# A fused attention and expert kernel: the order of V's turn and of two tile loads, and unit 0 in column groups

## The diff under test

SyncE issues the turn of unit 3's V and of unit 2's attention ahead of the loads of tiles 14 and 15, and the load of tile 13 ahead of the turns of tiles 10 and 11. Unit 0 is projected on 384 columns (three tiles), the first 8 and then the last 8 feature chunks, and then on the last 128 columns. The matmuls without a result, now 8 of 256 columns on constants, stand after the transposes of tile 1. In ScalarE's program a tile's root stands ahead of the copies of transposed tokens. The steps of the tiles are set anew.

```diff
-LN_STEPS = {(1, 10): (4, 0), (1, 11): (4, 1), (2, 1): (5, 0), (2, 2): (5, 1),
-            (2, 4): (6, 0), (2, 5): (6, 1), (2, 7): (7, 0), (2, 8): (7, 1)}
+LN_STEPS = {(1, 8): (4, 0), (1, 9): (4, 1), (2, 0): (5, 0), (2, 1): (5, 1),
+            (2, 3): (6, 0), (2, 4): (6, 1), (2, 6): (7, 0), (2, 7): (7, 1)}
-X_FIRST = {(1, 5): 4, (1, 9): 5, (2, 0): 6, (2, 1): 7, (2, 3): 8, (2, 6): 9,
-           (3, 0): 10, (3, 4): 11, (4, 0): 12, (4, 4): 13, (5, 0): 14, (5, 4): 15}
-X_SECOND = {(1, 6): 4, (1, 10): 5, (2, 0): 6, (2, 2): 7, (2, 5): 8, (2, 7): 9,
-            (3, 1): 10, (3, 5): 11, (4, 1): 12, (4, 5): 13, (5, 1): 14, (5, 5): 15}
-X_NORM = {(1, 8): 4, (1, 11): 5, (2, 2): 6, (2, 4): 7, (2, 7): 8, (2, 11): 9,
-          (3, 3): 10, (3, 7): 11, (4, 3): 12, (4, 7): 13, (5, 3): 14, (5, 7): 15}
+X_FIRST = {(1, 4): 4, (1, 8): 5, (2, 0): 6, (2, 1): 7, (2, 4): 8, (2, 6): 9,
+           (3, 0): 10, (3, 4): 11, (4, 0): 12, (4, 6): 13, (5, 0): 14, (5, 2): 15}
+X_SECOND = {(1, 4): 4, (1, 8): 5, (2, 0): 6, (2, 2): 7, (2, 5): 8, (2, 7): 9,
+            (3, 1): 10, (3, 5): 11, (4, 1): 12, (4, 7): 13, (5, 0): 14, (5, 3): 15}
+X_NORM = {(1, 6): 4, (1, 11): 5, (2, 2): 6, (2, 4): 7, (2, 7): 8, (2, 11): 9,
+          (3, 3): 10, (3, 7): 11, (4, 3): 12, (4, 9): 13, (5, 2): 14, (5, 5): 15}
...
             turn_att(1)
+            load_x(13)
             turn_tokens(10)
             turn_tokens(11)
-            for t in range(13, NT):
-                load_x(t)
             turn_v(3)
             turn_att(2)
+            load_x(14)
+            load_x(15)
             turn_tokens(12)
...
             def project_first():
-                e.wait_ge(xt_copied, 6)
+                e.wait_ge(xt_copied, 5)
                 e.wait_ge(ld_w[0][0], 16)
                 for m in range(3):
                     for c in range(8):
-                        part(bank(qkv_bank(m)), m, c, 0, 512)
-                e.wait_ge(xt_copied, 8)
+                        part(bank(qkv_bank(m)), m, c, 0, 384)
+                token_transposes(6)
+                token_transposes(7)
+                e.wait_ge(xt_copied, 6)
                 e.wait_ge(ld_w[1][0], 16)
                 for m in range(3):
                     for c in range(8, NCH):
-                        ins = part(bank(qkv_bank(m)), m, c, 0, 512)
+                        part(bank(qkv_bank(m)), m, c, 0, 384)
+                e.wait_ge(xt_copied, 8)
+                for m in range(3):
+                    for c in range(NCH):
+                        ins = part(bank(qkv_bank(m)), m, c, 0, 128, 384)
                     ins.then_inc(qkv_done)
...
-            for g in range(6):
+            for g in range(4):
                 token_transposes(g)
-            for j in range(6):
-                e.matmul(bank(0), sid, xln[:, 0:512], start=True, stop=True)
-            token_transposes(6)
-            token_transposes(7)
+            for j in range(8):
+                e.matmul(bank(0, 256), sid, cbuf[:, 0:512].bitcast(BF16),
+                         start=True, stop=True)
+            token_transposes(4)
+            token_transposes(5)
             project_first()
...
-            for t in range(3):
+            for t in range(4):
                 copy_tokens(2 * t)
-                x_root(t + 1)
-                x_half(t + 1)
-                if t == 2:
-                    copy_tokens(6)
+                if t < 3:
+                    x_root(t + 1)
                 copy_tokens(2 * t + 1)
-            copy_tokens(7)
+                if t < 3:
+                    x_half(t + 1)
...
+                    if (i, k) in X_ROOT:
+                        x_root(X_ROOT[i, k])
                     if (i, k) in LN_STEPS:
                         t, f = LN_STEPS[i, k]
                         copy_tokens(2 * t + f)
-                    if (i, k) in X_ROOT:
-                        x_root(X_ROOT[i, k])
```

More of the change, by code:

```diff
@@ L73 @@
 STEPS_LAST = 12
-LN_STEPS = {(1, 10): (4, 0), (1, 11): (4, 1), (2, 1): (5, 0), (2, 2): (5, 1),
-            (2, 4): (6, 0), (2, 5): (6, 1), (2, 7): (7, 0), (2, 8): (7, 1)}
-X_FIRST = {(1, 5): 4, (1, 9): 5, (2, 0): 6, (2, 1): 7, (2, 3): 8, (2, 6): 9,
-           (3, 0): 10, (3, 4): 11, (4, 0): 12, (4, 4): 13, (5, 0): 14, (5, 4): 15}
-X_SECOND = {(1, 6): 4, (1, 10): 5, (2, 0): 6, (2, 2): 7, (2, 5): 8, (2, 7): 9,
-            (3, 1): 10, (3, 5): 11, (4, 1): 12, (4, 5): 13, (5, 1): 14, (5, 5): 15}
-X_NORM = {(1, 8): 4, (1, 11): 5, (2, 2): 6, (2, 4): 7, (2, 7): 8, (2, 11): 9,
-          (3, 3): 10, (3, 7): 11, (4, 3): 12, (4, 7): 13, (5, 3): 14, (5, 7): 15}
[L86 to L89, removed]
+LN_STEPS = {(1, 8): (4, 0), (1, 9): (4, 1), (2, 0): (5, 0), (2, 1): (5, 1),
[6 more added lines that the diff above has]
+          (3, 3): 10, (3, 7): 11, (4, 3): 12, (4, 9): 13, (5, 2): 14, (5, 5): 15}
+X_ROOT = {(1, 5): 4, (1, 10): 5, (2, 1): 6, (2, 4): 7, (2, 7): 8, (2, 9): 9,
+          (3, 2): 10, (3, 6): 11, (4, 2): 12, (4, 8): 13, (5, 1): 14, (5, 4): 15}
+X_HALF = {(1, 6): 4, (1, 11): 5, (2, 2): 6, (2, 5): 7, (2, 8): 8, (2, 11): 9,
+          (3, 3): 10, (3, 7): 11, (4, 3): 12, (4, 9): 13, (5, 2): 14, (5, 5): 15}
 def done_at(i, k):
```

## What the kernel has to compute

```python
def attn(x, w_qkv, w_out):                 # x: 8 x 2048 x 2048, 16 heads of 128
    q, k, v = split(x @ w_qkv)             # per head
    scores = where(causal, (q / sqrt(128)) @ k.T, -1e10)
    return (softmax(scores) @ v) @ w_out

def ffn(x, weight, lora_A, lora_B, router_w):
    base = x @ weight.T
    w = top 2 of 8 of softmax(x @ router_w.T), normalised, others 0
    return base + 2.0 * sum_e w[e] * ((x @ lora_A[e].T) @ lora_B[e])

x = x + layernorm(attn(layernorm(x)))
x = x + layernorm(ffn(layernorm(x)))
```

## The kernel as it stood

| what | value |
|---|---|
| median of 3 runs | 1447.53 us (1446.64 to 1449.78) |
| profiled execution, its own time | 1448.69 us |
| span of its slowest core | 1447.2 us (cores 1440.6 to 1447.2) |
| TensorE busy | 1388.3 us, 96% |
| VectorE busy | 568.7 us, 39% |
| ScalarE busy | 528.1 us, 36% |
| TensorE's share of the chain that ended last | 91% |

### Its profile

The page is one execution under the profiler, slowest core; times in us unless marked ns, Lnnn a source line. Parts: engine busy times, 40 slices in busy tenths (PEclk is TensorE's granted clock), DMA queues, the critical chain, the costliest instruction groups (busy, mean ns, idle before and its releaser), DMA issues.

```text
span 1447.2 us, 26090 instructions; the slowest of 8 cores (1440.6 to 1447.2 us)
## 1 busy us (share of the span) xinstructions
PE 1388.3 (96%) x8427; PEld 727.7 (50%) x8586; DVE 568.7 (39%) x1299; ACT 528.1 (36%) x901; POOL 161.9 (11%) x321
## 2 busy tenths in 40 slices
PE   4879999999999999999999999999999999999997
PEld 2545555555555555555555554554444444444443
DVE  4664223232232322222332323314353447566664
ACT  4544533534534434345335343452122122122222
POOL 1110111111111111111111112211000000000000
PEclk9999999999999999999999999999999999999999
DMA  9993915415325145155153247869942263234332
GB/s 196 241 203 70 103 24 66 47 35 59 37 49 63 23 59 63 19 67 59 23 63 44 42 59 96 115 112 169 191 104 71 87 103 88 88 103 116 89 103 88
DMA packets 188018, 124.37 MB, mean 86 GB/s; under 512 B 123376, under 2 KB 173168, under 8 KB 185968
## 3 DMA queue, kind: packets, MB, share of 16 engines
q1 hardware_dynamic: 135200, 79.66, 25.0%
q0 software_dynamic: 52688, 43.03, 23.4%
HBM read 119.67 MB, written 16.78 MB: 94 GB/s over the span
## 4 chain that ended last, share of the span: by engine, by line
PE 91%; issue 2%; DMA 2%; DVE 2%; ACT 2%; SPq 1%; DVEq 0%; POOL 0%; ACTq 0%; POOLq 0%
PE PS L576 41%; PE PS L719 15%; PE PS L826 15%; PE PS L705 8%; PE PS L682 8%; DMA R<-R 2%; PE PS L583 1%; PE PS L849 1%; PE PS L837 1%; DMA R<-x 1%; SPq L338 1%; ACT R L1151 0%; DVE sst L890 0%; DVE sst L884 0%; PE PS L627 0%
## 5 line engine op out<-in xcount | busy, mean ns | idle before, releaser
L576 PE MATMUL PS<-R 128*128 128x512 bf16 x2774 | 697.8, 379 | 5.8 <-DMA R<-R 1.6
L1166 ACT ACTIVATE R<-PS,cbuf 128x512 bf16<-128x512 f32 (+3 forms) x640 | 384.2, 622 | 509.1 <-PE PS L682 498.5
L576 PEld LDWEIGHTS PS<-R 128*128 128x128 bf16 x2880 | 270.7, 98 | 273.1 <-issue 2.0
L826 PE MATMUL PS<-R 128*128 128x512 bf16 x998 | 226.5, 379 | 1.1
L719 PE MATMUL PS<-R 128*128 128x512 bf16 x1002 | 221.8, 379 | 1.9 <-DVE R L933 0.7
L682 PE MATMUL PS<-R 128*128 128x384 bf16 (+2 forms) x639 | 201.4, 347 | 1.3 <-ACT R L1166 0.4
L488 POOL TENSOR_TENSOR R<-R,cbuf 128x128 bf16<-128x128 bf16 x256 | 109.8, 432 | 764.0 <-ACT R L1166 763.5
L705 PE MATMUL PS<-R 128*128 128x129 bf16 x2176 | 166.1, 221 | 12.0 <-DMA R<-R 9.0
L705 PEld LDWEIGHTS PS<-R 128*128 128x128 bf16 x2176 | 142.7, 98 | 67.7 <-issue 15.9
L719 PEld LDWEIGHTS PS<-R 128*128 128x128 bf16 x1024 | 99.8, 98 | 119.7 <-issue 1.4
L826 PEld LDWEIGHTS PS<-R 128*128 128x128 bf16 x1024 | 98.8, 98 | 115.1
(11 more groups left out here) (66 smaller groups left out, 559.8 us busy)
## 6 DMA issues: line engine op xcount, KB each, us to landing
R<-x SPq DMA_DIRECT2D x64, 512.0 KB, 6.8
R<-wqkv POOLq DMA_DIRECT2D x32, 768.0 KB, 14.5
out<-R SPq DMA_DIRECT2D x15, 1024.0 KB, 3.9
R<-w_out POOLq DMA_DIRECT2D x16, 512.0 KB, 13.2
R<-weightT POOLq DMA_DIRECT2D x8, 1024.0 KB, 41.6
R<-R SPq DMA_TRANSPOSE x151, 3.3
out<-R SPq DMA_DIRECT2D x4, 256.0 KB, 2.5
R<-ra POOLq DMA_DIRECT2D x1, 544.0 KB, 11.4
```

The costliest lines, as they stand in the source:

```text
L576: ins = e.matmul(to, wbf[:, w:w + 128], R1[:, x:x + 512], start=(c == 0), stop=(c == 15))
L826: e.matmul(to, x2T[t % 2][:, 128 * c:128 * c + 128], wT[:, 2048 * c + 512 * f:2048 * c + 512 * f + 512], start=(c == 0), stop=False)
L1166: e.activation(slot(x)[:, o:512], bank(score_bank(x))[:, o:512], AF.Exp, bias=EBIAS, scale=1.0).then_inc(exp_done)
```

## Measured

About level: a run takes 0.28% less time than it did.

The changed kernel takes 1443.64 us (median of 9 runs, 1441.55 to 1447.46) against 1448.08 us before: a ratio of 0.9972, 95% interval 0.9960 to 0.9984. That is about 4 us faster, where 14.5 us were forecast. The profiled execution took 1443.64 us; its slowest core spans 1442.1 us.

What follows compares the result with a forecast made beforehand. The prediction took TensorE to bound the kernel, busy 96% of the span. Its terms, 7.66 + 1.7 + 1.61 + 3.5 = 14.5 us, gave 1433 us, between 1427 and 1441.

Steps and rivals of the forecast that it cites:

- V's turn: Unit 3's V: issued ahead of loads 14 and 15, it saves 7.66 us of wait plus about 1.7 us, counted as 9.4 us.
- unit 6's wait for tokens: Unit 6: its 1.61 us wait should go, as tiles 14 and 15 are normalised some steps sooner.
- 3.5 us at the front: Unit 0: beginning with three tiles brings Q's copy, tile 4's load and VectorE's run some 3.5 us sooner.
- half-clocked work: TensorE after unit 3's V wait: 3.31 us of work at granted clock 0.50, about 1.7 us more lost.
- The strongest counter-case: Loads 14 and 15 come late, VectorE blocks on tile 14, unit 6 waits 10 us or more: about 1451 us.
- all of the gain carried to the end: Whole kernel: nearly all that is gained in the first 135 us was to carry to the end.

## Review

### Why the prediction was half right, and its sum was not

The forecast was 1433 us, between 1427 and 1441 us: a gain of 14.5 us, made up of 9.4 us for V's turn, 1.61 us for unit 6's wait for tokens and 3.5 us at the front. Measured were 1443.64 us, about 4 us less than before. Below, the start of VectorE's copy of a unit's Q marks how far a kernel has come, as the mean of the eight cores.

**The main cause of the gain was V's turn, as forecast.** Issuing unit 3's V ahead of the loads of tiles 14 and 15 was to give 7.66 us of wait and 1.7 us of half-clocked work, 9.4 us. With this alone (and unit 2's attention turn, which moves along), on the kernel before, the time fell by 7.7 us (ratio 0.9947), and the stretch from unit 4's to unit 5's copy of Q from 19.6 us to 11.3 us, 8.2 us without rounding. The mechanism was right, and two errors in the size partly cancelled. The wait was read on one core, the slowest of one execution, where it was 7.66 us; on the other seven it was 4.1 to 6.5 us, and the mean of all is 6.0 us. The work behind the wait was taken from one stretch of 4 us, while on that core 5.7 us of work ran at a granted clock of 0.50, 4.5 us on the mean. Half of that is 2.3 us; 6.0 and 2.3 make 8.3 us, as an estimate.

**One step failed by being left out: the load of tile 13 ahead of the turns of tiles 10 and 11.** The sum had no term for it. The forecast looked at the loads that came out of V's way, not at the one that went into the way of other turns. Right behind that load the issue of tile 10's turn took 5.05 to 6.00 us, where it had taken 1.67 to 1.81 us before; tile 11's turn stood behind it, and unit 4 waited 2.4 to 4.0 us for its tokens, 0.6 to 1.9 us before the change. On five of the eight cores TensorE then worked a while at half clock. With the load put back behind the turns the wait was gone and the kernel was 4.2 us faster (ratio 0.9943 in place of 0.9972). This is the largest single loss.

**The other step that failed is the 3.5 us at the front, and its sign was wrong.** Three tiles first were to bring Q's copy, tile 4's load and VectorE's run through the tiles forward by 3.5 us. Unit 0 did start 2.4 us sooner (26.8 us in place of 29.2 us), but only after 1.5 to 2.7 us of waiting for the weights, and its Q was copied 1.6 us later than before (38.47 us against 36.85 us). The load of tile 4 waits for that copy. VectorE began on tile 4 at 45.2 us, 1.1 us sooner than before and not 3.5 us, and owed that to its earlier steps: with the old ones it began at 47.0 us. With unit 0 put back as it was, matmuls without a result and ScalarE's order included, the changed kernel was 3.0 us faster, so this term alone is wrong by 5.1 us at Q's copy and by 6.5 us in the time, the largest error in the sum. Inside the unit two things took the time. Q is complete only after 64 of 96 matmuls and the transposes of tile 3: on a core whose granted clock stayed at 1.00 its copy began 10.3 us after the unit's start, 7.6 us in the old form. And on six of the eight cores unit 0 now ran in part at half clock (a granted clock of 0.50 on five, the doubled spacing of the weight loads on the sixth), on one of them for 5.7 us of work; the copy began 11.6 to 13.1 us after the start there. The forecast named the weights and the narrow matmuls, and gave neither a price; the clock at the front it did not name. With unit 0 put back no core's clock fell there. Whether the wait for the weights or the changed matmuls without a result brought the half clock, no run shows.

**The new steps, which the sum priced only for unit 6, carry about 4 us.** With the old steps in the changed kernel all of its gain was gone (1.0002 of the time before). The new ones let TensorE wait 1.5 us, not 5.9 us, for copies of tokens in units 1 and 2, and take unit 6's wait for tokens away: from unit 5's to unit 6's copy of Q the mean is 15.4 us, 16.9 us before, as the term of 1.61 us had it. But that term isn't net. The statistics of tiles 14 and 15 moved into early steps of unit 5, a tile's root held ScalarE's queue for them, and the scores of unit 5 waited 1.5 us for an exponential on every core (0.2 us on the slowest core with the old steps). From unit 4's to unit 6's copy of Q, V's turn alone takes 28.7 us, and the full change with tile 13's load put back behind the turns takes 30.1 us: here the new steps move a wait and win nothing. No run has the steps of the last tiles alone.

**The four sizes together.** V's turn -7.7, the steps -4.3, tile 13 +4.2 and unit 0 +3.0 make -4.8 us; measured are -4 us. They come from different starting points and need not add up, and no run takes V's turn out of the changed kernel, so the sum is a rough check and no proof that nothing else plays.

**The strongest counter-case did not happen.** Tiles 14 and 15 loaded behind two turns were to block VectorE and make unit 6 wait 10 us. Unit 6 waits for no tokens after the change. The 1.5 us wait of unit 5's scores is not a small form of it: on the slowest core tile 14's halves had landed by 105.94 us, and VectorE came to them at 110.03 us without waiting.

**Last, not all of the gain carried to the end, though the forecast had nearly all of it do so.** At unit 6's copy of Q the mean core is 7.2 us ahead of the kernel before (127.4 us against 134.6 us), in the same execution at the end 6.2 us (1433.2 us against 1439.5 us), the slowest core 5.1 us, and in the measured time it is 4 us. Some cores lose more near 870 us, where W_out's loads begin: from unit 58's to unit 59's copy of Q it takes 11.7 to 15.8 us by core after the change, 11.7 to 13.7 us before. On the slowest core it is a 2.0 us wait of products with V, and a granted clock of 0.57 behind it, from 876 to 880 us. No run took this apart.

### What to carry to other kernels

A queue that issues in order has to be read as a list, and each moved load can have a price for every item that it now stands ahead of: pull the urgent item forward and leave the others where they are. Whether the price is paid depends on who waits. With V's turn alone put ahead, the loads of tiles 14 and 15 made the issue of tile 12's turn 7.2 to 9.4 us long, 4.0 to 5.1 us before, and unit 6's wait for it stayed below 2 us. An earlier start of a stage is worth nothing by itself; ask when the first result that others wait for is ready, and at which clock the stage starts, because splitting a stage by columns can delay every one of its results. When one execution's slowest core gives a wait its size, look at the other cores before it goes into a sum.

### What the runs showed of the hardware

The issue of a DMA transpose is not a fixed cost of the queue. The same turn of tile 10's tokens holds SyncE's queue for 1.67 to 1.81 us before the change, 5.05 to 6.00 us right behind a tile's load, and 1.69 to 3.36 us with that load put behind it (eight cores each).

A wait can cost more than itself. Unit 4's wait is 3.1 us on the mean, and without it the stretch from unit 3's to unit 4's copy of Q is 4.1 us shorter; on the slowest core a granted clock of 0.60 follows the wait. It does not follow every time: after waits of 2.6 to 2.7 us on three cores the granted clock stayed at 1.00, after one of 2.4 us on another it fell.
